# Recurrence of a two-layer block: integer turn counts, one square per step, norms of four items together, and a polynomial begun by GpSimd

### Which function is being tuned?

```python
z = x @ W_in
z = conv_general_dilated(z, w_conv, padding=[(3, 0)], ...) + b_conv   # 4 taps, by feature
x_val, x_gate = z[..., :D].reshape(B, L, K, H), silu(z[..., D:2 * D])
p_w = (exp(clip(score_scale * s_raw, -20, 20)) * time_w)[..., None]
x5 = x_val[..., None]
phi = x5 * theta
w = softmax(deriv_logits)
poly = w[0] + w[1] * x5 - w[2] * square(x5)
merged = concatenate([p_w * poly * cos(phi), p_w * poly * sin(phi), p_w], axis=-1)
num_re, num_im, den = split(cumsum(merged, axis=1), 3, axis=-1)
inv_den = 1.0 / maximum(den, 1e-4)
re, im = num_re * inv_den, num_im * inv_den        # (B, L, K, H * M)
mean_sq = (sum(square(re), -1) + sum(square(im), -1)) / (2.0 * H * M)
rsq = rsqrt(mean_sq[..., None] + 1e-05)
y = (re * rsq * norm_scale[:H * M]) @ W_re + (im * rsq * norm_scale[H * M:]) @ W_im
s = y.reshape(B, L, D) * x_gate @ W_out
x = x + s * g                                      # g: gate of the first layer's other branch
xn = layernorm(x)                                  # what the second layer starts from
```

### What was edited?

- Turn counts: ScalarE writes the scaled value into an int32 tile (the conversion rounds) instead of adding 1.5 * 2^23 to it in float32; VectorE's subtraction of that constant goes, and its next instruction reads the integer.
- Squares: the two running sums of a step lie side by side in one tile, and one ScalarE instruction of 2048 columns squares both. GpSimd's two copies of their last columns become one.
- Norms: TensorE adds the squares of four items up in 16 rows of PSUM; ScalarE takes logarithm and exponential once for four items, on 16 partitions; TensorE spreads the result over 128 rows again, one PSUM tile for each item. VectorE multiplies W_re and W_im's product by the gate first (gated) and by the norm later (normed), where it multiplied gate and norm and then the product.
- Polynomial: GpSimd makes (dv3 * xv + dv1) * xv; VectorE keeps the last instruction.
- Order: the output tiles 0 to 6 come 4 steps later; inv_std and normalize of a tile stand in the step of the next tile's gate_out.

```diff
@@ -79,10 +79,18 @@
             kex[4 * cc + r // 32, cc, r] = 1
             kex[32 + 4 * cc + r // 32, cc, r] = 1
     c["c_kexp"] = kex.reshape(64, 8 * 128)
-    bo = np.zeros((128, 128), BF16NP)
-    for r in range(128):
-        bo[r, (r // 32) * 32:(r // 32) * 32 + 32] = 1
-    c["c_bones"] = bo
+    sel = np.zeros((128, 96), BF16NP)
+    spread = np.zeros((16, 4, 128), BF16NP)
+    for i in range(4):
+        for r in range(128):
+            sel[r, i * 16 + i * 4 + r // 32] = 1
+            spread[i * 4 + r // 32, i, r] = 1
+    for g in range(2):
+        for j in range(16):
+            sel[16 * g + j, 64 + g * 16 + j] = 1
+            sel[32 + 16 * g + j, 64 + g * 16 + j] = 1
+    c["c_msel"] = sel
+    c["c_rexp"] = spread.reshape(16, 512)
     return c
 
 
@@ -765,8 +773,14 @@
 
 def out_step(s):
 
-    j, q = divmod(s - 35, 4)
+    j, q = divmod(s - 39, 4)
     return (j, q) if 0 <= j < 7 else (None, None)
+
+
+def spread_norms(s):
+
+    g, q = divmod(s - 19, 16)
+    return (4 * g + 2 * q, 4 * g + 2 * q + 1) if 0 <= g < 3 and q < 2 else ()
 
 
 def psum_ring():
@@ -779,10 +793,12 @@
             users += [("z", 2 * it + 2 + kind), ("cv", 2 * it + 2 + kind)]
         if m == 2 and it + 1 < NI:
             users.append(("bc", it + 1))
+        users += [("rs", i) for i in spread_norms(s)]
         j, q = out_step(s)
         if q == 0:
             users.append(("out", j))
     users.append(("out", 7))
+    users += [("rs", i) for i in range(12, 16)]
     return {u: n % 2 for n, u in enumerate(users)}
 
 
@@ -846,11 +862,13 @@
         j, q = out_step(s)
         if s == 30:
             load_x(0)
+        if q == 0 and j > 0:
+            turn(j - 1)
+            load_x(j)
         if q == 0:
             store(j)
-        if q == 2:
-            turn(j)
-            load_x(j + 1)
+    turn(6)
+    load_x(7)
     store(7)
     for i in (8, 9, 10):
         load_x(i)
@@ -879,6 +897,16 @@
         else:
             gp.tensor_copy(z[:, 0:3], tail).then_inc(S["g_halo"], 1)
 
+    def poly(it):
+        dv, ut, xv = m["dv128"], m["ut"], m[f"xv{it % 2}"]
+        gp.wait_ge(S["a_xv"], it + 1)
+        if it > 0:
+            gp.wait_ge(S["v_pp"], it)
+        gp.tensor_scalar(out=ut[:], in0=xv[:], scalar1=dv[:, 3:4], scalar2=dv[:, 1:2],
+                         op0=ALU.mult, op1=ALU.add).then_inc(S["g_line"], 1)
+        gp.wait_ge(S["g_line"], it + 1)
+        gp.tensor_tensor(ut[:], xv[:], ut[:], ALU.mult).then_inc(S["g_poly"], 1)
+
     def next_wz(n):
         if n + 3 < 2 * NI:
             gp.wait_ge(S["p_cv"], n + 1)
@@ -888,17 +916,19 @@
     for n in range(2):
         halo(n)
         next_wz(n)
+    poly(0)
     for s in range(NS):
         it, mm = divmod(s, 4)
         kind = new_kind(s)
+        if mm == 2 and it + 1 < NI:
+            poly(it + 1)
         if kind is not None:
             halo(2 * it + 2 + kind)
         if s < 32:
-            for r in range(2):
-                ci = 2 * s + r
-                gp.wait_ge(S[f"v_scan{r}"], s + 1)
-                gp.tensor_copy(m["carr"][:, ci:ci + 1],
-                               m[f"cs{r}{s % 2}"][:, W - 1:W]).then_inc(S["g_carry"], 1)
+            gp.wait_ge(S["v_scan1"], s + 1)
+            gp.tensor_copy(m["carr"][:, 2 * s:2 * s + 2],
+                           bass.AP(m[f"cs{s % 2}"], W - 1, [[2 * W, 128], [W, 2]])).then_inc(
+                               S["g_carry"], 1)
         if kind is not None:
             next_wz(2 * it + 2 + kind)
         if s == 40:
@@ -956,32 +986,43 @@
 
     def contract(s):
         it, mm = divmod(s, 4)
-        h, c = divmod(it, 8)
+        g, i = divmod(it, 4)
         k = s % 2
-        if mm == 0:
-            if it > 0:
-                te.wait_ge(S["a_lm"], it)
+        if s % 16 == 0:
+            if g > 0:
+                te.wait_ge(S["a_lm"], g)
             for x in range(2):
-                a = h * W + x * 512
-                te.matmul(PM[:, x * 512:(x + 1) * 512], m["kexp"][:, c * 128:(c + 1) * 128],
+                a = g // 2 * W + x * 512
+                te.matmul(PM[0:16, x * 512:(x + 1) * 512],
+                          m["msel"][0:64, 64 + g % 2 * 16:80 + g % 2 * 16],
                           m["d2"][:, a:a + 512], start=True, stop=False)
         te.wait_ge(S["a_sq"], s + 1)
         for r in range(2):
             for x in range(2):
-                ins = te.matmul(PM[:, x * 512:(x + 1) * 512], m["bones"][:],
-                                m[f"sq{r}{k}"][:, x * 512:(x + 1) * 512], start=False,
-                                stop=(mm == 3 and r == 1))
-        if mm == 3:
+                ins = te.matmul(PM[0:16, x * 512:(x + 1) * 512],
+                                m["msel"][:, i * 16:(i + 1) * 16],
+                                m[f"sq{k}"][:, r * W + x * 512:r * W + (x + 1) * 512],
+                                start=False, stop=(s % 16 == 15 and r == 1))
+        if s % 16 == 15:
             ins.then_inc(S["p_msq"], 1)
         if mm == 0 and it > 0:
-            te.wait_ge(S["v_y"], it)
+            te.wait_ge(S["v_y0"], it)
         for r in range(2):
             for x in range(2):
                 ins = te.matmul(PY[:, x * 512:(x + 1) * 512],
                                 m["wyb"][:, (r * 4 + mm) * 128:(r * 4 + mm + 1) * 128],
-                                m[f"cs{r}{k}"][:, x * 512:(x + 1) * 512],
+                                m[f"cs{k}"][:, r * W + x * 512:r * W + (x + 1) * 512],
                                 start=(mm == 0 and r == 0), stop=(mm == 3 and r == 1))
         ins.then_inc(S["p_y"], 1)
+
+    def spread_norm(it):
+        P = take("rs", it, "v_y", it + 1)
+        te.wait_ge(S["a_rn"], it // 4 + 1)
+        for x in range(2):
+            ins = te.matmul(P[:, x * 512:(x + 1) * 512],
+                            m["rexp"][:, it % 4 * 128:(it % 4 + 1) * 128],
+                            m["rn"][:, x * 512:(x + 1) * 512], start=True, stop=True)
+        ins.then_inc(S["p_rs"], 1)
 
     def project_out(i, P):
         te.wait_ge(S["v_y"], 8 * (i // 8) + 8)
@@ -1011,13 +1052,17 @@
             project_conv(2 * it + 2 + kind)
         if mm == 2 and it + 1 < NI:
             spread(it + 1)
+        for i in spread_norms(s):
+            spread_norm(i)
         j, q = out_step(s)
         if q == 0:
             project_out(j, take("out", j, "v_mul", j + 1))
     contract(NS - 1)
     project_out(7, take("out", 7, "v_mul", 8))
-    places = [(PS[:, 0:1024], held[0]), (PS[:, 1024:2048], held[1]), (PY, (S["v_y"], 16)),
-              (PM, (S["a_lm"], 16))]
+    for i in range(12, 16):
+        spread_norm(i)
+    places = [(PS[:, 0:1024], held[0]), (PS[:, 1024:2048], held[1]), (PY, (S["v_y0"], 16)),
+              (PM, (S["a_lm"], 4))]
     for i in range(8, 16):
         P, done = places[i % 4]
         te.wait_ge(*(done if i < 12 else (S["v_mul"], i - 3)))
@@ -1032,34 +1077,20 @@
 
     def poly(it):
         b, ut = it % 2, m["ut"]
-        xv = m[f"xv{b}"][:]
-        v.wait_ge(S["a_xv"], it + 1)
-        if it > 0:
-            v.wait_ge(S["v_pp"], it)
-        step.up(v.tensor_scalar(out=ut[:], in0=xv, scalar1=dv[:, 3:4], scalar2=dv[:, 1:2],
-                                op0=ALU.mult, op1=ALU.add))
-        v.wait_ge(step.sem, step.n)
-        step.up(v.tensor_tensor(ut[:], xv, ut[:], ALU.mult))
-        v.wait_ge(step.sem, step.n)
+        v.wait_ge(S["g_poly"], it + 1)
         v.wait_ge(S["p_bc"], it + 1)
         v.scalar_tensor_tensor(out=m[f"pp{b}"][:], in0=ut[:], scalar=dv[:, 0:1],
                                in1=ring_ps(K, "bc", it), op0=ALU.add,
                                op1=ALU.mult).then_inc(S["v_pp"], 1)
 
-    def turns(s):
-        v.wait_ge(S["a_u"], s + 1)
-        f = m[f"frac{s % 2}"][:]
-        step.up(v.tensor_scalar(out=f, in0=f, scalar1=MAGIC, scalar2=None,
-                                op0=ALU.subtract))
-        return step.n
-
-    def rest(s, turned):
+    def rest(s):
         it, mm = divmod(s, 4)
         th = it % 8 * 4 + mm
         f = m[f"frac{s % 2}"][:]
-        v.wait_ge(step.sem, turned)
-        v.scalar_tensor_tensor(out=f, in0=m[f"xv{it % 2}"][:], scalar=thd[:, th:th + 1], in1=f,
-                               op0=ALU.mult, op1=ALU.subtract).then_inc(S["v_frac"], 1)
+        v.wait_ge(S["a_u"], s + 1)
+        v.scalar_tensor_tensor(out=f, in0=m[f"xv{it % 2}"][:], scalar=thd[:, th:th + 1],
+                               in1=f.bitcast(I32), op0=ALU.mult,
+                               op1=ALU.subtract).then_inc(S["v_frac"], 1)
 
     def values(s, r):
         it = s // 4
@@ -1080,23 +1111,23 @@
         if r == 0 and s >= 2:
             v.wait_ge(S["p_y"], s - 1)
             if s < 34:
-                v.wait_ge(S["g_carry"], 2 * s - 2)
-        v.tensor_tensor_scan(m[f"cs{r}{s % 2}"][:], vr[:], vr[:], init, ALU.add,
+                v.wait_ge(S["g_carry"], s - 1)
+        v.tensor_tensor_scan(m[f"cs{s % 2}"][:, r * W:(r + 1) * W], vr[:], vr[:], init, ALU.add,
```

(117 more changed lines are left out.)

### Where does the old version spend its time?

One profiled execution on the slowest core, in us unless ns is written; L12 is line 12 of the kernel. 1 busy time (PEld: TensorE's weight loads), 2 busy tenths in 40 slices (PEclk: granted clock), 3 DMA queues, 4 the chain that ended last, 5 costly groups with the idle time before them and its releaser, 6 DMA issues.

```text
span 2293.9 us, 24959 instructions; the slowest of 8 cores (2283.0 to 2293.9 us)
## 1 busy us (share of the span) xinstructions
PE 1631.1 (71%) x7314; PEld 650.7 (28%) x7445; DVE 1362.8 (59%) x1789; ACT 1248.1 (54%) x1441; POOL 175.9 (8%) x244
## 2 busy tenths in 40 slices
PE   0066457666666664669999987897387888876786
PEld 0022122222222221234444433233263222321222
DVE  8788589999988888644331026236564434342654
ACT  1474288989878877521111123123254777777783
POOL 1000032333100000000000000000020000000000
PEclk9987777787866777779999999899558999998998
DMA  6453311010131311454541031001121000002233
GB/s 165 107 113 60 51 23 28 14 28 14 28 65 37 61 34 32 113 139 74 92 74 28 1 47 22 5 10 23 18 47 33 10 15 10 15 6 46 74 100 112
DMA packets 103707, 113.34 MB, mean 49 GB/s; under 512 B 80148, under 2 KB 80564, under 8 KB 101496
## 3 DMA queue, kind: packets, MB, share of 16 engines
q1 hardware_dynamic: 91192, 71.05, 12.4%
q0 software_dynamic: 12384, 40.69, 11.2%
HBM read 115.96 MB, written 16.81 MB: 58 GB/s over the span
## 4 chain that ended last, share of the span: by engine, by line
PE 42%; DVE 22%; ACT 17%; issue 15%; DMA 2%; DVEq 1%; ACTq 0%; SPq 0%; POOL 0%; POOLq 0%; another core or an unknown queue 0%
PE PS L1384 10%; PE PS L1400 5%; DVE cs L1084 4%; PE PS L2005 3%; PE PS L2052 3%; PE PS L2027 3%; PE PS L1607 3%; PE PS L992 3%; PE PS L929 2%; ACT wgu L2257 2%; DVE rt L1630 2%; ACT pt L2257 2%; PE PS L941 2%; ACT sqr L1693 1%; DVE frac L1061 1%
## 5 line engine op out<-in xcount | busy, mean ns | idle before, releaser
L1384 PE MATMUL PS<-xn_fm,wgu 128*128 128x512 bf16 x1003 | 221.1, 380 | 1.3 <-issue 0.2
L971 PE MATMUL PS<-sq,bones 128*128 128x512 bf16 x254 | 94.6, 511 | 123.8 <-ACT sq L1236 123.3
L929 PE MATMUL PS<-xn_fm,wz 128*128 128x512 bf16 x499 | 131.3, 418 | 27.8 <-SPq L2310 24.7
L1084 DVE TENSOR_TENSOR_SCAN cs<-vr,carr 128x1024 bf16<-128x1024 bf16 x64 | 147.5, 2336 | 0.0
L2257 ACT ACTIVATE wgu<-PS,negb 128x1024 bf16<-128x1024 f32 (+2 forms) x128 | 122.4, 986 | 44.6 <-PE PS L2027 44.5
L1084 DVE TENSOR_TENSOR_SCAN cs<-vr 128x1024 bf16<-128x1024 bf16 x64 | 143.5, 2274 | 0.0
L2257 ACT ACTIVATE pt<-PS,negb 128x1024 bf16<-128x1024 f32 (+2 forms) x128 | 121.4, 978 | 38.2 <-PE PS L2027 38.2
L1480 ACT ACTIVATE rl<-PS 128x1024 bf16<-128x1024 f32 x32 | 32.8, 1025 | 199.0 <-PE PS L1384 199.0
L1384 PEld LDWEIGHTS PS<-xn_fm,wgu 128*128 128x128 bf16 x1024 | 100.5, 98 | 121.6 <-issue 1.8
L2005 PE MATMUL PS<-RQ,wgu 128*128 128x512 bf16 x500 | 127.2, 397 | 9.3 <-DVE RV L2201 8.4
L1236 ACT ACTIVATE sq<-cs 128x1024 bf16<-128x1024 bf16 x128 | 127.7, 1045 | 5.4 <-DVE cs L1084 4.9
(11 more groups left out here) (303 smaller groups left out, 3285.2 us busy)
## 6 DMA issues: line engine op xcount, KB each, us to landing
wz<-l_wz POOLq DMA_DIRECT2D x32, 384.0 KB, 5.3
xt<-x SPq DMA_DIRECT2D x8, 1024.0 KB, 7.0
wgu<-l_wgu POOLq DMA_DIRECT2D x8, 1024.0 KB, 11.7
wgu<-l_wproj POOLq DMA_DIRECT2D x32, 256.0 KB, 3.9
RQ<-x SPq DMA_DIRECT2D x16, 512.0 KB, 5.0
out<-RQ SPq DMA_DIRECT2D x16, 512.0 KB, 3.7
xres<-x SPq DMA_DIRECT2D x10, 512.0 KB, 4.7
x<-sgt SPq DMA_DIRECT2D x10, 512.0 KB, 2.6
```

The source lines that it names most:

```text
L929: ins = te.matmul(P[:, s * 512:(s + 1) * 512], wz[:, dc * 128:(dc + 1) * 128], m["xn_fm"][:, a:a + 512], start=(dc == 0), stop=(dc == 7))
L971: ins = te.matmul(PM[:, x * 512:(x + 1) * 512], m["bones"][:], m[f"sq{r}{k}"][:, x * 512:(x + 1) * 512], start=False, stop=(mm == 3 and r ...
L1084: v.tensor_tensor_scan(m[f"cs{r}{s % 2}"][:], vr[:], vr[:], init, ALU.add, ALU.bypass).then_inc(S[f"v_scan{r}"], 1)
L1384: ins = te.matmul(PS[:, bb + f * 512:bb + (f + 1) * 512], w[:, dc * 512 + f * 128:dc * 512 + (f + 1) * 128], X[:, dc * T + tt * 512:dc * T ...
```

### What were the times without the change?

| what | value |
|---|---|
| time, median of 3 runs | 2295.74 us (2293.0 to 2408.2) |
| profiled execution, its own time | 2295.98 us |
| span of its slowest core | 2293.9 us (the cores: 2283.0 to 2293.9) |
| granted TensorE clock, mean of the cores' means | 0.86 |
| busy over the span | PE 71%, VectorE (DVE) 59%, ScalarE (ACT) 54%, GpSimd (POOL) 8% |
| turn counts, first and last of 64 on ScalarE | start at 287.0 and 925.1 us |

### What was predicted before the run?

VectorE's in-order list was taken to set the pace of the 64 recurrence steps, ScalarE close behind. The terms 67 - 45 - 15 - 10 + 35 gave 32 us saved: forecast 2264 us, range 2215 to 2312.

### Did it help?

New time over old: 1.0208, so slower.

| | time (median, range) | ratio to the kernel before, 95% interval |
|---|---|---|
| before | 2320.89 us of 4 runs (2293.0 to 2408.2) | |
| after | 2337.99 us of 4 runs (2335.82 to 2356.57) | 1.0208 [1.0118, 1.0298] |

The change made the kernel 2.1% slower, where 2264 us and a range of 2215 to 2312 had been forecast. The ratio leaves out two slow runs of the kernel before (2346.05 and 2408.2 us), so it is not the quotient of the two medians. The profiled execution after the change took 2356.57 us, some 20 more than the other three; that excess is in the ratio, but it lies behind the recurrence, in code that the change does not touch: from 1500 to 2290 us the granted clock of core 0 was 0.80 and before 0.87.

What follows compares the result with a forecast made beforehand.

Steps and rivals of the forecast that it cites:

- GpSimd's instructions would hold up halo, convolution and spread: In step 2 of an item, GpSimd's two polynomial instructions delay halo, convolution and spread weights: about 15 us more.
- The slower side: GpSimd's two instructions exceed 8 us of an item; pp, halo and gate wait 4 us more in 16 items: about 2325 us.
- the engines would block each other for 45 us of VectorE's time: In the recurrence, GpSimd's two full-size instructions per item block VectorE's scans and products for some 45 us in all.
- The estimate of 3 to 4 us for the two GpSimd instructions: The polynomial's two full-size instructions on GpSimd take together an estimated 3 to 4 us per item.
- 67 us less on VectorE: In the 64 steps: subtractions 44 us and polynomial line and product 32 us removed, gate product 9 us back.
- About 35 us from ScalarE's removed waits: In the recurrence, waits removed on ScalarE's side return about 35 us.
- About 10 us for the longer tail: Sums, moments and normalize of tile 6 and four norm products come ahead of the last outputs: about 10 us.

### Why was the prediction wrong?

**The main cause.** GpSimd's two polynomial instructions were put ahead of the three halo columns in its in-order queue. The convolution, the gate and the spread of the weights hang on those columns, and the last product of the polynomial hangs on the spread. VectorE therefore stood still for 101.6 us in 14 items before that product, against 1.8 us in 4 items before the change. Shown from three sides: with the halo put ahead of the polynomial again and the rest left as changed, the kernel stood at 0.9975 of the time before [0.9927, 1.0024] instead of 1.0208 [1.0118, 1.0298]; with the polynomial back on VectorE it stood at 0.9894 [0.9872, 0.9916]; and moving the polynomial alone in the old kernel cost 3.5%, to 2371.75 us, with a wait of 107.3 us before the same product.

**That GpSimd's instructions would hold up halo, convolution and spread: right mechanism, far too small.** The prediction gave it about 15 us. This is the step that failed; it measured 102 us of waiting, and the order's share of the time was 2.3%, some 53 us. The trace of the kernel before had the chain: in one item (460 to 470 us of core 0) the spread ended 1.7 us before the last product, and in four others VectorE already waited for it. Three columns that come 8 us later (468.79 instead of 460.63 in that item) can't be hidden there. The prediction named the chain but did not add its parts up. In that item of the kernel after they read: polynomial done at 468.85, convolution and spread at 473.6, while VectorE was ready at 465.5. The slower side that it named, at 2325 us with a chance of 0.10, was this mechanism, with 4 us of waiting in an item where 7.3 were measured.

Together with the 45 us below, the prediction charged GpSimd's two instructions with 60 us. By the runs the charge is about 104 (an estimate: with the polynomial put back on VectorE and the rest as changed, the ratio fell from 1.0208 to 0.9894, which is 72 us, and the 32 us of work that had left VectorE were lost as well).

**That the engines would block each other for 45 us of VectorE's time: wrong in direction.** Scans hold GpSimd up, and hardly the reverse. GpSimd's first instruction takes 1.19 us alone and took up to 5.67 beside two scans. Of the scans, four pairs of the second half took 5.40 instead of 4.59 us, 3 us in all. The held-up instruction is a part of the late halo: had it taken 1.19 us in the item at 460 us, the memset of these columns would have come at about 464.4 us (an estimate: 460.69 + 1.19 + 2.34, and the gap of 0.15) and not at 468.79. No run takes the hold-up away and keeps the order, so its share of the 102 us is open.

**The estimate of 3 to 4 us for the two GpSimd instructions: right.** They measured 1.19 and 2.34 us when nothing held them up. Beside the scans the two took 7.2 us on average.

**67 us less on VectorE: right as work, wrong as time.** Integer turn counts alone took 44 us off VectorE and gave 24 (ratio 0.9897 [0.9874, 0.9919]): waits for the cosine and the norm grew by 8 us, and where the rest went is not traced. With the polynomial kept on VectorE, the turn counts, squares and norms together gave 1.06%, no more than the turn counts alone at 1.03%: squares and norms took 15 us off the 64 steps, and the longer tail behind them gave 11 back.

**About 35 us from ScalarE's removed waits: too much.** Before, VectorE waited 27.2 us in all for ScalarE's cosine (15.6), turn count (6.4) and norm (5.2), so there were no 35 to return. After, the last two are gone and the wait for the cosine is 15.2 us: some 12 came back. The cosine is waited for in 8 steps instead of 15, but in the three steps where norms are made the wait grew, to 3.34, 3.21 and 1.97 us from 1.25, 1.19 and 0.38. In the first of them the cosine starts at 457.26 us in both kernels, and VectorE's second scan ends at 455.31 instead of 457.39. In its place came a wait that the prediction missed: x for the next output tile is loaded in the same step in which it is added, and seven tiles waited 23.8 us for it. Loading it two steps after the gate_out of the tile before took 0.3% off, with the polynomial on VectorE; the intervals of the two runs touch.

**About 10 us for the longer tail: right.** From the last turn count to the first matmul of the next stage it is 80.4 us before (925.1 to 1005.5) and 92.5 after (949.9 to 1042.4), 12 more.

Put into the prediction's sum, these sizes give 67 - 102 - 3 - 24 - 12 + 12, a loss of 62 us where 44 were measured. The waits are therefore not all time lost; which of them other waits would have filled is not traced.

### What carries over to other kernels?

Before moving work to a lightly used engine, list what stands behind it in that engine's queue and who waits for that: here the wait of 102 us was for a memset of 0.10 us. Put the short instructions that others wait for ahead of the long one. Then ask whether the move pays at all: here, in the better order, 47 us of waiting for GpSimd stood against 32 us of work saved, and leaving the polynomial on VectorE was still 0.8% faster. And cost the moved instruction by its time beside what runs at that place, here up to 5.67 us for one of 1.19.

### What did the runs show of the hardware?

GpSimd beside VectorE's scans: the tensor_scalar of 128x1024 float32 took 1.19 us alone and 5.67 beside two back-to-back scans, ending 0.8 us after the second one. In the second half GpSimd got in between the two scans in four items, and then the pair took 5.40 instead of 4.59 us. The timeline of such an item in the kernel after:

```profile
619.74 3.63 POOL L905 TENSOR_SCALAR ut<-xv,dv 128x1024 f32<-128x1024 f32 x1 [3.42 <-ACT xv L1229]
620.10 5.40 DVE L1115 TENSOR_TENSOR_SCAN cs<-vr,carr 128x1024 bf16<-128x1024 bf16 x2
623.52 4.13 POOL L908 TENSOR_TENSOR ut<-xv,ut 128x1024 f32<-128x1024 f32 x1
```

The Trainium skill, SBUF — State Buffer, section "Who interferes with whom", says that a VectorE instruction with two SBUF inputs contends with a GpSimd instruction that reads SBUF, that this contention is an exclusive lock, and that the order of issue decides who blocks. The lock agrees with both items shown. The order of issue does not come out of them so simply: in the item at 460 us GpSimd's instruction starts at 460.69 us, beside VectorE's last instruction before the scans, and ends after both, at 466.36. No run here took the second SBUF input away to test it.

GpSimd's product of two 128x1024 float32 tiles took 2.34 us where VectorE's took 1.22, that is 1.9 times. The Trainium skill, GPSIMD Engine Reference, section "Elementwise — side-by-side cycle accounting", gives 1.96 times for a float32 add of 2048 columns, twice the size; the trace agrees.

ScalarE's turn count written as int32 without the bias tile took 1.13 us and as float32 with it 1.22, and VectorE's subtraction read the int32 operand at its old 1.28 us. One square of 2048 columns took 1.90 us, two of 1024 took 2.00.
